# Splitting x into f16 halves before the transpose, and transposing by DMA

**Trace summary.** How to read it: one execution, slowest core, us unless ns; L and a number is a source line. 1 busy time by engine, 2 the same in 40 slices (tenths; PEclk the granted TensorE clock), 3 DMA queues, 4 the chain that set the end, 5 groups by cost and what they waited for, 6 DMA issues and landing times.

```text
span 1092.5 us, 16537 instructions
## 1 busy us (share of the span) xinstructions
PE 1058.3 (97%) x5348; PEld 624.1 (57%) x5348; DVE 869.0 (80%) x1522; ACT 441.9 (40%) x1026; POOL 15.5 (1%) x34
## 2 busy tenths in 40 slices
PE   7999989999999999999999999999999999999986
PEld 4555544565565655655656556556565565565554
DVE  4662598878978879789789698897896987977992
ACT  3441454245424533454245234542452444424330
POOL 0000000000000000000000000000000000000000
PEclk9998998999999999999999999999999999999998
DMA  5232232323332324233334241333332423324132
GB/s 183 87 86 82 83 96 83 111 59 117 103 108 78 115 84 132 53 107 109 91 96 120 84 131 51 106 108 77 110 116 92 116 64 102 114 71 113 38 77 63
DMA packets 97807, 104.25 MB, mean 95 GB/s; under 512 B 12924, under 2 KB 82812, under 8 KB 94457
## 3 DMA queue, kind: packets, MB, share of 16 engines
q1 hardware_dynamic: 97784, 103.96, 31.9%
HBM read 61.32 MB, written 6.81 MB: 62 GB/s over the span
## 4 chain that ended last, share of the span: by engine, by line
issue 99%; POOL 0%; POOLq 0%; DVE 0%
POOL rstd L328 0%; POOLq L326 0%; POOLq L328 0%; DVE y L609 0%; POOL identity L320 0%; POOL identity L324 0%; POOLq L324 0%; POOL eps L322 0%; POOL minus_half L321 0%; POOLq L812 0%
## 5 line engine op out<-in xcount | busy, mean ns | idle before, releaser
L660 PE MATMUL bank<-xT,G 128*128 128x512 f16 (+1 forms) x728 | 265.7, 365 | 15.5 <-DVE G L523 15.5
L661 PE MATMUL bank<-xT,G 128*128 128x512 f16 (+1 forms) x728 | 265.4, 365 | 0.0
L662 PE MATMUL bank<-xT,G 128*128 128x512 f16 (+1 forms) x728 | 265.4, 364 | 0.0
L660 PE MATMUL bank<-V,pT 128*128 128x512 f16 x676 | 257.1, 380 | 4.9 <-DMA pT<-probs 4.9
L407 ACT ACTIVATE probs<-probs,exp_bias 128x512 f32<-128x512 f32 (+1 forms) x182 | 123.5, 680 | 336.4 <-DVE total L587 318.7
L661 PE MATMUL bank<-V,pT 128*128 128x512 f16 x676 | 257.0, 380 | 0.0
L662 PE MATMUL bank<-V,pT 128*128 128x512 f16 x676 | 257.0, 380 | 0.0
L537 DVE SCALAR_TENSOR_TENSOR probs<-bank,r_all,adj_t 128x512 f32<-128x512 f32 (+1 forms) x182 | 128.8, 708 | 67.9 <-PE bank L662 65.0
L568 DVE STREAM_TRANSPOSE probs<-pairs 128x512 uint32<-128x512 uint32 x156 | 161.6, 1117 | 0.0
L334 ACT ACTIVATE adj_t<-adj_t 128x512 f32<-128x512 f32 (+1 forms) x182 | 100.2, 583 | 114.5 <-DMA adj_t<-in_adj_dram 114.5
L560 DVE TENSOR_TENSOR pairs<-probs,pairs 128x512 f16<-128x512 f32 x156 | 105.8, 732 | 36.4 <-ACT pairs L334 36.1
(11 more groups left out here) (70 smaller groups left out, 783.2 us busy)
## 6 DMA issues: line engine op xcount, KB each, us to landing
adj_t<-in_adj_dram SPq DMA_DIRECT2D x25, 1663.5 KB, 6.9
pT<-probs SPq DMA_DIRECT2D x312, 64.0 KB, 2.0
pT<-probs SPq DMA_DIRECT2D x312, 48.0 KB, 1.9
x_in<-in_x_dram SPq DMA_DIRECT2D x50, 256.0 KB, 2.6
out_dram<-y SPq DMA_DIRECT2D x25, 256.0 KB, 2.1
adj_t<-in_adj_dram SPq DMA_DIRECT2D x1, 1455.6 KB, 8.2
probs<-in_L_gnn_W_q_dram SPq DMA_DIRECT2D x4, 256.0 KB, 4.5
adj_t<-in_L_gnn_W_v_dram SPq DMA_DIRECT2D x4, 256.0 KB, 5.6
```

What stands on the lines that cost most here:

```text
L660: nc.tensor.matmul(dst, lhs[0], rhs[0], start=(j == 0), stop=False)
L661: nc.tensor.matmul(dst, lhs[0], rhs[1], start=False, stop=False)
L662: return nc.tensor.matmul(dst, lhs[1], rhs[0], start=False, stop=(j == n - 1))
```

**Timings so far.**

| | before |
|---|---|
| time, median of 3 runs | 1094.89 us (1091.44 to 1095.67) |
| profiled execution | 1094.31 us, span 1092.5 us |
| TensorE matmul busy, of the span | 1058.3 us (97%) |
| VectorE busy | 869.0 us (80%) |
| ScalarE busy | 441.9 us (40%) |
| 20 to 80 us: TensorE busy, granted clock | 59.58 of 60 us, 1.00 |
| 20 to 80 us: VectorE, ScalarE busy | 37.58 us, 25.49 us |

**Reference program.**

```python
q = x @ W_q.T + b_q
k = x @ W_k.T + b_k
v = x @ W_v.T + b_v
z = (q @ k.T) / math.sqrt(512) * adj            # adj: 3327 x 3327, zeros and ones
z = jnp.where(z == 0.0, -10000.0, z)
out = relu(softmax(z, axis=1) @ v)
return layernorm(x + out)
```

**Change tried.** ScalarE and VectorE split x in its own layout into a new tile `x_half` (one buffer for even chunks, one for odd). SyncE waits for both halves and issues two DMA transposes from `x_half` into `xT`, then the load of the chunk after next. TensorE no longer transposes x; its V product waits for the transposes' landing, and so does the next split of the same parity, since it overwrites `x_half`.

```diff
+        x_half = probs[1][:, KD * D:KD * D + 2 * D].bitcast(f16).rearrange("p (o h n) -> p o h n", o=2, h=2)
...
             def load_chunk(c, odd):
 
-                load_x(c, odd, [(x_transposed, c - 1), (r_dot, c - 1)])
+                load_x(c, odd, [(xT_low, c - 1), (r_dot, c - 1)])
+
+            def transpose_x(c, odd):
+
+                sp.wait_ge(xT_high, c + 1)
+                sp.wait_ge(xT_low, c + 1)
+                for h in range(2):
+                    sp.dma_start(xT[:, :, h, bass.ds(c * P, P)], x_half[:, odd, h, :], transpose=True
+                                 ).then_inc(xT_landed[odd], 16)
...
-            with sp.Fori(2, PAIRS - 1) as p:
-                load_chunk(2 * p, 0)
-                load_chunk(2 * p + 1, 1)
...
+            with sp.Fori(1, PAIRS - 2) as p:
+                for odd in range(2):
+                    transpose_x(2 * p + odd, odd)
+                    load_chunk(2 * p + odd + 2, odd)
...
             def take_transposed_x(c, odd):
-                act.wait_ge(x_transposed, c + 1)
-                copy(xT[:, :, 0, bass.ds(c * P, P)], t_bank[odd][:, :].rearrange("p (k n) -> p k n", k=KD)
-                     ).then_inc(xT_high, 1)
+                act.wait_ge(x_loaded[odd], landed(c, odd))
+                wait(act, xT_landed[odd], 16 * (c - odd))
+                copy(x_half[:, odd, 0, :], x_in[odd][:, :]).then_inc(xT_high, 1)
...
             def take_transposed_x(c, odd):
                 dve.wait_ge(xT_high, c + 1)
-                nc.vector.tensor_tensor(xT[:, :, 1, bass.ds(c * P, P)],
-                                        t_bank[odd][:, :].rearrange("p (k n) -> p k n", k=KD),
-                                        xT[:, :, 0, bass.ds(c * P, P)], ALU.subtract).then_inc(xT_low, 1)
+                wait(dve, xT_landed[odd], 16 * (c - odd))
+                nc.vector.tensor_tensor(x_half[:, odd, 1, :], x_in[odd][:, :], x_half[:, odd, 0, :], ALU.subtract
+                                        ).then_inc(xT_low, 1)
...
-            def transpose_x(c, odd):
-                pe.wait_ge(x_loaded[odd], landed(c, odd))
-                wait(pe, xT_low, c - 1)
-                for k in range(KD):
-                    last = nc.tensor.transpose(t_bank[odd][:, k * P:(k + 1) * P], x_in[odd][:, k * P:(k + 1) * P],
-                                               identity[:, :])
-                last.then_inc(x_transposed, 1)
-
             def v_rows(c, odd):
-                pe.wait_ge(xT_low, c + 1)
+                pe.wait_ge(xT_landed[odd], 16 * (c - odd) + 32)
...
             def prepare_pair(p):
                 for odd in range(2):
-                    c = 2 * p + odd
-                    if not isinstance(c, int) or c > 0:
-                        transpose_x(c + 1, 1 - odd)
-                    v_rows(c, odd)
+                    v_rows(2 * p + odd, odd)
```

More of the change, by code:

```diff
@@ L147, in graph_attention_kernel @@
             "identity_ready", "bk_rows_ready", "wv_transposed", "wvT_high", "wvT_low", "c_product", "c_ready"))
-        x_transposed, xT_high, xT_low, r_dot, r_ready, v_product, v_high, v_low = (sem(n) for n in (
-            "x_transposed", "xT_high", "xT_low", "r_dot", "r_ready", "v_product", "v_high", "v_low"))
+        xT_landed = [sem(f"xT_landed{i}") for i in range(2)]
+        xT_high, xT_low, r_dot, r_ready, v_product, v_high, v_low = (sem(n) for n in (
+            "xT_high", "xT_low", "r_dot", "r_ready", "v_product", "v_high", "v_low"))
         a_product, a_high, a_low, g_bias_product, g_bias_ready = (sem(n) for n in (
@@ L244, in _ @@
                          ).then_inc(bv_loaded, 16)
-            load_chunk(2, 0)
-            load_chunk(3, 1)
+            for c in range(2):
+                transpose_x(c, c)
+                load_chunk(c + 2, c)
             sp.dma_start(wk_in, w_k.rearrange("(k p) n -> p k n", p=P)).then_inc(wk_loaded, 16)
-            with sp.Fori(2, PAIRS - 1) as p:
-                load_chunk(2 * p, 0)
-                load_chunk(2 * p + 1, 1)
-            load_chunk(TILES - 2, 0)
-            load_chunk(TILES - 1, 1)
+            with sp.Fori(1, PAIRS - 2) as p:
+                for odd in range(2):
+                    transpose_x(2 * p + odd, odd)
+                    load_chunk(2 * p + odd + 2, odd)
+            for c in range(TILES - 4, TILES):
+                transpose_x(c, c % 2)
+                if c + 2 < TILES:
+                    load_chunk(c + 2, c % 2)
             def load_adj(t, odd):
@@ L263, in load_residual @@
                 if isinstance(t, int) and t < 2:
-                    free = [(x_transposed, TILES), (r_dot, TILES)]
+                    free = [(xT_low, TILES), (r_dot, TILES)]
                 load_x(t, odd, free)
@@ L686, in prepare_pair @@
                 for odd in range(2):
-                    c = 2 * p + odd
-                    if not isinstance(c, int) or c > 0:
-                        transpose_x(c + 1, 1 - odd)
-                    v_rows(c, odd)
+                    v_rows(2 * p + odd, odd)
             pe.wait_ge(identity_ready, 4)
-            for c in range(2):
-                transpose_x(c, c)
             pe.wait_ge(bk_rows_ready, 1 + KD)
@@ L772, in times_v @@
                         last.then_inc(pT_free[g], 1)
-            transpose_x(TILES - 1, 1)
             v_rows(TILES - 2, 0)
```

**Estimate beforehand.** TensorE set the preparation's pace at 3.02 us a chunk; the change's loop, 5.0 us + T for two chunks, would replace it. With T = 4 a chunk takes 4.5 us, costing 37 us: 1131 us predicted, range 1104 to 1190.

**Effect.** Change in run time: +4.6%.

The changed kernel takes 1145.41 us (median of 4 runs, 1142.31 to 1147.43) against 1095.28 us for the kernel before, run beside it (median of 4 runs, the three of before and one more): 1.046 times as long (95% interval 1.044 to 1.048), 50 us slower.

What follows compares the result with a forecast made beforehand.

Steps and rivals of the forecast that it cites:

- the loop: V of chunk c to V of chunk c + 2, through splits, transposes and landing: 5.0 us + T, a chunk half of that.
- splits of 2.2 us: Behind the last V matmul, ScalarE and VectorE take the V halves, then x up to its low half: 2.2 us.
- 4 us from the low half to the landing of both transposes: T, from semaphore to landing of a chunk's two DMA transposes: estimated at 4 from a plain 64 KB copy's 2.0 us.
- the V product in that loop: TensorE's V product behind the transposes' landing: 2.59 us plus a tail of 0.2.
- the 9.0 forecast: Time from V of chunk c to V of chunk c + 2: 5.0 us + T, with T = 4; 4.5 us a chunk.
- the lower clock: TensorE, idle between products, may be granted a lower clock, which would add to the cost; no size given.
- 37: Cost in us over 25 chunks of the preparation, at 4.5 us a chunk instead of 3.02, with T = 4.
- the gain: Removing TensorE's four transposes per chunk in the preparation saves at most 26 x 0.43 = 11 us, about 1%.
- 1084 us: Opposite case: transposes land within about 1 us of their wait, TensorE runs without gaps; faster by over 0.5% had chance 0.04.

**Why the prediction was right on the side, and what it got wrong.**

The main cause of the 50 us is that the change puts a trip through the DMA queue into a loop that was closed on chip: the split of x for a chunk stands behind V of two chunks before in the order of ScalarE and VectorE, so the transposes start late and TensorE waits for their landing, 3.1 to 3.8 us in each pair of chunks and 39.7 us over the loop. With the split alone moved one chunk earlier, and the same transposes, the kernel took 1109.81 us instead of 1145.41: 35.6 of the 50 us came back.

- The forecast of 1131 us with a range from 1104 to 1190 held: 1145.41 us. It had the loop right: splits of 2.2 us (measured 2.20), and 4 us from the low half to the landing of both transposes (4.15 to the V product). That the 4 us fit so well is partly luck: they were estimated from a plain copy's 2.0 us for two transfers one behind the other, but the second transpose is issued 1.3 us behind the first and lands 2.4 us after its own issue.
- The term that was mis-sized is the V product in that loop. It was put at 2.59 us plus a tail of 0.2, at the full clock; it measured 4.44 us, because TensorE, idle for 3.1 to 3.8 us before it, ran much of it at the lower of its two clock levels. A pair of chunks took 10.8 us there and 10.5 us in the mean, instead of the 9.0 forecast. The prediction named the lower clock, but gave it no price. With 13 spare matmuls in the gap the clock stayed at 1.00, a pair took 9.1 to 9.2 us and the kernel 1127.51 us: the clock costs 16 to 18 us, and the loop at the full clock 32 to 34 us, where the forecast for it had been 37. That 37 counted 25 chunks; the trace has eleven periods of two, and at 9.0 us each they would have cost 11 x (9.0 - 6.04) = 33 us. So the sum had one term too large and one much too small.
- The step that failed is the gain. TensorE's four transposes, 0.43 us of a 3.02 us chunk, were counted as up to 11 us gained, and the time without their cost, if the DMA transposes land within about 1 us, as 1084 us. Leaving out every transpose of x, on TensorE and by DMA, gave 1092.02 us (0.9993 of before, 0.9974 to 1.0013). Under TensorE's 3.02 us lay a ring of ScalarE and VectorE of 2.98 us: V, x, dot product, its finish, and V again. Only when ScalarE finished the dot product behind V, so that the ring opened, did a chunk fall to 2.65 us and the kernel to 1088.07 us (0.993). So with the order of ScalarE and VectorE left as it is, even transposes that land at once would have gained at most 3 us, by that interval.
- The 4 us to the landing were estimated from plain copies, so what transposing itself adds had no price of its own. Plain copies of the same bytes in the same place took 3.5 us from the low half to the V product, against 4.15, and the kernel 1136.81 us: of the 50 us only 8 to 9 go with the transposing, mostly by its longer issue (1.19 us each against 0.62).

The Trainium skill (DMA: Bandwidth & Descriptors, Rules for kernel authors) asks to issue a DMA early and to wait for it late, so that its fixed setup cost overlaps. The runs agree: the same two transposes, issued from a split one chunk earlier, cost about 15 us instead of 50.

**What to carry to other kernels.**

Before an on-chip step is replaced by a DMA, follow the loop that it closes, through the order of every engine's stream and not only the semaphores, and add the DMA's whole time from wait to landing; if it doesn't fit, the producer must be moved earlier first. An engine that is 100% busy in a stage does not prove that freeing it gains its time: look how far below it the next ring of waits lies (here 2.98 against 3.02 us). And a TensorE that is made to wait may pay twice, once in the gap and once in a lower clock behind it.

**What the runs showed of the hardware that was not expected.**

- Spare matmuls in an idle gap of TensorE made the kernel 17.9 us faster, as the granted clock over a pair of chunks went from 0.84 to 1.00.
- TensorE kept a granted clock of 1.00 from 30 to 90 us when it was busy for 45 of 60 us with gaps of 0.5 to 1.3 us between the V products, and had 0.81 from 30 to 80 us when it was busy for 32 of 50 us, with a gap of 3.1 to 3.8 us in each pair of products.
- On SyncE's queue a DMA transpose of 128x512 f16 took 1.19 us to issue and a plain copy of the same bytes 0.62 us; they landed 2.4 and 2.3 us after their issue.
